# The router's work for finished batches placed inside the attention's steps, and w1 split there and passed through DRAM

## The chip, the cores and the metric

The kernel runs on one core of a Trainium2 chip. The metric is the device time of one execution in microseconds (us), lower is better. An engine is named as in the profile: PE (TensorE matmuls), PEld (its weight loads), DVE (VectorE), ACT (ScalarE), POOL (GpSimd), SP (SyncE, which here only starts DMAs).

## What is computed

Two layers over x of 8 batches x 512 tokens x 256. The part that matters is the second one: cross attention with 16 heads, and then a mixture of 8 experts in which every token goes to its two best.

```python
# L1_xattn: q from layernorm(x), k and v from the context
scores = jnp.einsum('bhid,bhjd->bhij', qh, k) * SCALE
out = jnp.einsum('bhij,bhjd->bhid', softmax(scores), v)
x = x + jnp.tanh(g_xattn[1]) * jnp.einsum('bte,de->btd', out, W0)
# L1_ffn, on layernorm(x)
router_logits = jnp.einsum('bsd,de->bse', x, gate_w)
top_logits, top_idx = jax.lax.top_k(router_logits, TOP_K)      # TOP_K = 2
top_w = jax.nn.softmax(top_logits, axis=-1)
h = jax.nn.silu(jnp.einsum('bsd,edf->ebsf', x, w1))            # 8 experts, 256 -> 512
y = jnp.einsum('ebsf,efd->ebsd', h, w2)                        # 512 -> 256
x = x + jnp.tanh(g_ffn[1]) * jnp.einsum('ebsd,bse->bsd', y, combine)
```

## The kernel before

The program is a row of phases, each a block in which every engine has its own hand-written instruction list; a phase ends when all engines have ended their lists. Nothing but that written order and the semaphores in it sets the order of the work. The phases of this document are, in order, `attention_phase` (L1373), `router_phase` (L1867), `experts_phase` (L2167) and `combine_phase` (L2361).

**Attention.** 64 steps: step s is head pair p = s % 8 of batch b = s // 8. The engines' lists are written for one batch (`body`), run once for batch 0, then twice per turn of a hardware loop (`Fori`) of three turns for batches 1 to 6, then once for batch 7. A step works on four query tiles m = 0..3. For each, PE makes the scores of both heads (`scores`), DVE takes the row maximum (`row_max`), ACT the exponentials and their sums (`exponents`), DVE the reciprocal of the sums (`invert`), POOL multiplies by it (`divide`), PE transposes the probabilities (`turn`) and DVE and ACT copy them out of PSUM (`copy_turned`). PE then multiplies the previous step's probabilities by v (`weigh_v`, 32 matmuls) and by w0 (`output`), and DVE adds the result to x (`add_out`). One PSUM bank, `jp` (tile `at_proj`), holds the q projection of the next step (`project_q`); ACT and DVE split it into a high and a low part, `q_high` and `q_low` (tile `at_q_stack`), and `q_low` raises the semaphore `q_lo`, after which `jp` is free. In the same bank PE transposes the normalized x of the next batch (`turn_xn`), one half in step p = 5 and the other in p = 6; `xn_high` and `xn_low` read it.

DVE's list of one step, in order: row_max(0), invert(3 of the step before), copy_turned, invert(0), copy_turned, add_out, row_max(1), row_max(2), then a **slot** in which the next batch's norm is made in pieces (p = 0 to 4), then invert(1), copy_turned, q_low, row_max(3), invert(2), copy_turned, add_out. PE's list: scores(0), project_q, turn(2), output, scores(1), turn(3), scores(2), turn(0), weigh_v, scores(3), turn(1), output. This order matters below: what stands in DVE's slot comes before q_low, and what PE does in `jp` between weigh_v and scores(3) waits for q_low.

**Router.** For each batch: layernorm of x, transposes, ACT's copies, 16 small matmuls with gate_w, then a chain of small DVE operations (top two, masks, counts, ranks by two matmuls, row numbers), and on POOL eight indirect DMAs of 128 rows each, four for the first choice and four for the second, which scatter the normalized rows into the DRAM buffer `expert_in`. Before the second four, POOL adds B*S to each row's own number, which is sent along, and so waits until the first four have landed. Beside that SP loads w1 per expert, ACT and DVE split it into `w1_hi` and `w1_lo`, and SP loads w2 as one DMA. When all counts are known, SP also writes a padding tile behind each expert's rows (`pads_ready`, L1934) and DVE makes the table of blocks.

**Experts.** 71 blocks of 128 rows in a loop; the first loads wait for the end of the router phase.

## Time and profile before

| | us |
|---|---|
| device time, median of 3 runs | 1930.54 (1929.03 to 1930.66) |
| the profiled execution | 1934.07 |
| its span in the trace | 1932.3 |
| attention phase, first DVE work to last add_out | about 540 to 1479.6 |
| router phase, to PE's first expert matmul | 1479.9 to 1607.1 |
| expert blocks | 1607.1 to 1885.8 |
| combine and store | 1885.8 to 1932.3 |
| PE, DVE, ACT, POOL busy | 86%, 65%, 50%, 47% |

The stages were told apart by the lines of the code in the timeline. The shares of busy time are means over all stages; in the attention PE is busy nearly all the time, in the router nobody is. The profiled execution is 3.5 us slower than the median.

### The profile page before, as it was taken

What the parts mean: (1) busy time and instruction counts of PE and PEld (TensorE: products, weight loads), DVE (VectorE), ACT (ScalarE), POOL (GpSimd) and SP (SyncE); (2) the same over time, 40 slices, a digit from 0 to 9 for tenths busy, and PEclk for the clock granted to TensorE, in tenths of its full rate; (3) what the DMA queues carried; (4) which work ended last, traced back from release to release, by engine and by line L of the source; (5) the groups of instructions that cost most, each with busy time, mean ns of one, the idle gap of its engine ahead of it and who ended that gap; (6) DMA issues with size and microseconds to landing.
All of it is one profiled execution on the core that took longest, in us unless ns stands there. A gap on an engine that the chain in (4) does not pass through costs nothing. (4 is left out here: it accounts for less than half of the span.)

```text
span 1932.3 us, 36652 instructions
## 1 busy us (share of the span) xinstructions
PE 1654.0 (86%) x10234; PEld 1321.8 (68%) x10251; DVE 1253.4 (65%) x2844; ACT 959.6 (50%) x2076; POOL 906.4 (47%) x1039
## 2 busy tenths in 40 slices
PE   5576639999979999999999999999997527999990
PEld 3376627777757787777777777787875525888880
DVE  5556746767557777777878777777775752444435
ACT  2244336666556667666667666666664211222220
POOL 2023254444256566665666656566662671222220
PEclk9787669999989999999999999999998557999995
DMA  6355134444442122222222222222210361222218
GB/s 232 89 123 115 39 106 154 164 148 163 150 141 87 59 72 79 72 89 74 68 65 78 72 79 83 67 71 73 72 50 23 118 226 58 71 65 71 71 60 263
DMA packets 115821, 191.13 MB, mean 99 GB/s; under 512 B 13200, under 2 KB 57360, under 8 KB 113360
## 3 DMA queue, kind: packets, MB, share of 16 engines
q1 hardware_dynamic: 104384, 167.29, 28.1%
q0 software_dynamic: 6480, 17.74, 2.5%
q10 hardware_dynamic: 4800, 4.20, 0.7%
q8 instruction: 75, 1.23, 0.3%
q14 instruction: 82, 0.67, 0.1%
HBM read 130.22 MB, written 58.89 MB: 98 GB/s over the span
## 5 line engine op out<-in xcount | busy, mean ns | idle before, releaser
L1796 POOL TENSOR_SCALAR xnT<-xnT,at_inverse_sums 128x512 f32<-128x512 f32 x512 | 349.1, 696 | 337.8 <-DVE at_inverse_sums L1682 334.4
L1511 PE MATMUL at_turned<-ident,xnT 128*128 128x128 f32 x2048 | 267.6, 274 | 1.3 <-POOL xnT L1796 1.0
L1511 PEld LDWEIGHTS at_turned<-ident,xnT 128*128 128x128 f32 x2048 | 240.6, 141 | 37.5 <-POOL xnT L1796 3.8
L1616 ACT ACTIVATE xnT<-at_scores_b,at_neg_max 128x512 f32<-128x512 f32 x256 | 176.6, 690 | 123.1 <-DVE at_neg_max L1688 120.8
L1688 DVE TENSOR_REDUCE at_neg_max<-at_scores_b 128x1 f32<-128x512 f32 x256 | 175.0, 684 | 39.8 <-PE at_scores_b L1503 33.8
L1616 ACT ACTIVATE xnT<-at_scores_a,at_neg_max 128x512 f32<-128x512 f32 x256 | 175.2, 685 | 0.0
L1688 DVE TENSOR_REDUCE at_neg_max<-at_scores_a 128x1 f32<-128x512 f32 x256 | 174.3, 681 | 0.0
L2235 POOL DMA_INDIRECT expert_result<-ex_y,ex_result_numbers x71 | 68.3, 962 | 220.5 <-DVE ex_result_numbers L2340 167.7
L1810 POOL TENSOR_TENSOR at_k_lo_twice<-at_k_raw,at_k_hi_twice 128x512 fp32r<-128x512 f32 x128 | 161.6, 1284 | 0.2 <-POOL at_k_hi_twice L1804 0.2
L2315 ACT ACTIVATE ex_hidden<-ex_h_psum 128x512 f32<-128x512 f32 x71 | 42.4, 597 | 208.0 <-PE ex_h_psum L2266 208.0
L1502 PE MATMUL at_scores_b<-at_k_hi_twice,at_q_stack 128*128 128x512 f32 x256 | 136.1, 532 | 6.5 <-issue 3.8
L1695 DVE COPY at_probs_T<-at_turned 128x512 f32<-128x512 f32 x128 | 87.2, 681 | 82.5 <-PE at_turned L1511 82.5
L1695 DVE COPY xnT<-at_turned 128x512 f32<-128x512 f32 x128 | 87.2, 681 | 78.2 <-PE at_turned L1511 78.2
L2282 PE MATMUL ex_y_psum<-route_w,ex_hidden_T 128*128 x568 | 134.9, 380 | 0.9 <-DVE ex_hidden_T L2330 0.9
L1534 PE MATMUL at_out<-at_w,at_o_T 128*128 128x256 f32 x512 | 132.0, 380 | 1.5 <-DVE x_res L1703 0.8
L1524 PE MATMUL at_out<-at_probs_T,at_v 128*64 128x256 f32 x1024 | 117.6, 382 | 1.1 <-DVE x_res L1703 1.1
L1524 PE MATMUL at_out<-xnT,at_v 128*64 128x256 f32 x1024 | 117.6, 382 | 0.0
L1624 ACT ACTIVATE at_probs_T<-at_turned 128x512 f32<-128x512 f32 x128 | 76.5, 597 | 75.3 <-PE at_turned L1511 75.3
L1624 ACT ACTIVATE xnT<-at_turned 128x512 f32<-128x512 f32 x128 | 76.3, 596 | 71.0 <-PE at_turned L1511 70.7
L2282 PEld LDWEIGHTS ex_y_psum<-route_w,ex_hidden_T 128*128 128x128 f32 x568 | 102.9, 191 | 12.3 <-issue 1.1
L1703 DVE SCALAR_TENSOR_TENSOR x_res<-at_out,tanh_gates,x_res 128x512 f32 (+1 forms) x128 | 95.5, 746 | 14.0 <-PE at_out L1534 8.7
L2325 DVE TENSOR_TENSOR ex_rows_T_lo<-ex_rows_turned,ex_rows_T_hi 128x256 fp32r<-128x256 f32 x71 | 30.2, 425 | 114.2 <-ACT ex_rows_T_hi L2308 114.2
(292 smaller groups left out, 3822.0 us busy)
## 6 DMA issues: line engine op xcount, KB each, us to landing
at_k_raw<-k_rows SPq DMA_DIRECT2D x256, 128.0 KB, 2.7
v_rows<-bn_v_out SPq DMA_DIRECT2D x32, 512.0 KB, 2.8
k_rows<-bn_k_out SPq DMA_DIRECT2D x32, 512.0 KB, 2.9
at_w_q<-wq_halves SPq DMA_DIRECT2D x64, 256.0 KB, 2.9
at_v<-v_rows SPq DMA_DIRECT2D x16, 1024.0 KB, 4.8
ex_rows<-expert_in SPq DMA_DIRECT2D x72, 128.5 KB, 2.1
gate_raw_weights<-M_rows SPq DMA_DIRECT2D x16, 512.0 KB, 6.3
x_res<-in_x SPq DMA_DIRECT2D x8, 512.0 KB, 5.2
```

The source lines that it names most:

```text
L1502: pe.matmul(bank[:], qs[:, u, hd, q], kh[:, u, hd, :], start=True, stop=False)
L1511: last = pe.transpose(tp[hd][:, j, :], pr[:, m, hd, j * P:(j + 1) * P], k.ident[:])
L1524: last = pe.matmul(op[HALVES[hd], g * 2 * P:(g + 1) * 2 * P], v[:, p // GP_, j, at:at + HD], pT[p % 2][:, g, hd, j, :], start=(j == 0), st ...
L1534: last = pe.matmul(op[:, t * D:(t + 1) * D], oT[:, (2 * g + t) * P:(2 * g + t + 1) * P], w0[:, p, :], start=True, stop=True)
L1616: act.activation(pr[:, m, hd, :], bank[:], ACT.Exp, bias=nmax[:, m, hd:hd + 1], accum_out=sums[:, m, hd:hd + 1]).then_inc(exped, 1)
L1624: act.activation(pT[u][:, m // 2, 0, :, at], tp[0][:], ACT.Copy).then_inc(a_copied, 1)
L1688: dve.tensor_reduce(nmax[:, m, hd:hd + 1], bank[:], AX.X, ALU.max, negate=True).then_inc(maxed, 1)
L1695: dve.tensor_copy(pT[u][:, m // 2, 1, :, at], tp[1][:]).then_inc(b_copied, 1)
L1703: dve.scalar_tensor_tensor(out=xs, in0=op[:].rearrange("p (t e) -> p t e", t=2), scalar=k.tg[:, 2:3], in1=xs, op0=ALU.mult, op1=ALU.add).t ...
L1796: pool.tensor_scalar(pr[:, m, hd, :], pr[:, m, hd, :], rinv[:, m, hd:hd + 1], 1.0, ALU.mult, ALU.mult).then_inc(normed, 1)
L1810: last = pool.tensor_tensor(kl[:, u, hd, :], kr[:, u, hd, :], kh[:, u, hd, :].bitcast(F32), ALU.subtract)
L2282: last = pe.matmul(yp[u][:], hT[:, u, f, :], ro.w2[:, bass.ds(e, 1), f, :], start=(f == 0), stop=(f == FC - 1))
```

## The change

1. The attention's loop is gone: all eight batches are written out, with constant wait values.
2. The router's work for a batch r is put into the attention's steps. In the body of batch r + 1: statistics in DVE's slot of p = 1, the mean and variance in p = 2, POOL's inverse deviation and DVE's normalize in p = 3, PE's transposes in p = 4 (half ahead of scores(3), half behind turn(1)), the logits in p = 7. In the body of batch r + 2: the two best in DVE's slot of p = 0, the counts in p = 1 and then PE's ranks, the row numbers in p = 2, POOL's scatters of the first choice in p = 3 and 4 (two each) and of the second in p = 6 and 7. Transposes, logits and ranks all use the bank `jp` and wait for `q_lo`.
3. The attention's own norm for the next batch moves to p = 4 (all statistics, 4 tiles) and p = 5; its two transposes both go to p = 6, the second behind turn(1), with its xn_low behind copy_turned.
4. w1: per batch SP loads one expert's w1 (p = 2), ACT makes the high part (p = 5), POOL the low part (p = 6 and 7, 128x512 each), and SP stores both to a DRAM buffer `w1_halves`. The router phase loads both halves and w2, three DMAs of 512 KB per expert, 24 in all; before, it loaded w1 and w2 once, 8 x 512 KB and 4096 KB.
5. What is left of the router phase: the logits of batch 6, everything of batch 7, 16 scatters instead of 64, the block table, the padding.

The rows are normalized straight into the tile that is scattered, so ACT's copies of them (L2041) are gone. The tiles of `RouterState` hold two batches' rows.

```diff
-            body(0, 0, True, False)
-            with eng.Fori(0, (B - 2) // 2) as i:
-                body(2 * i + 1, 1, False, False)
-                body(2 * i + 2, 0, False, False)
-            body(B - 1, 1, False, True)
+            for b in range(B):
+                body(b, b % 2)
+        def flags(b):
+            return b == 0, b == B - 1, b >= 1, b >= 2      # first, last, r1, r2
...
 # SP
+                        if p == 2:
+                            if not first:
+                                sp.wait_ge(rt.w1_out, 32 * b)
+                            load_w1(b)
+                        if p == 7:
+                            store_w1(b)
...
 # PE
+                def turn_rows(r, w, c, s):
+                    if c == 0:
+                        pe.wait_ge(rt.normed, r + 1)
+                        pe.wait_ge(q_lo, s + 2)
+                    else:
+                        pe.wait_ge(rt.copied, DC * r + 1)
...
+                def make_logits(r, s):
+                    pe.wait_ge(rt.copied, DC * r + 2)
+                    pe.wait_ge(q_lo, s + 2)
...
+                def ranks(r, s):
+                    pe.wait_ge(rt.step, RS * r + 11)
+                    pe.wait_ge(q_lo, s + 2)
...
                             weigh_v(b1, p1, s - 1)
-                        if p in (5, 6) and not last:
+                        if p == 1 and r2:
+                            ranks(b - 2, s)
+                        if p == 4 and r1:
+                            turn_rows(b - 1, 1 - w, 0, s)
+                        if p == 6 and not last:
                             pe.wait_ge(q_lo, s + 2)
-                            turn_xn(b + 1, p - 5, jp[:])
+                            turn_xn(b + 1, 0, jp[:])
+                        if p == 7 and r1 and not last:
+                            make_logits(b - 1, s)
                         scores(s, p, 3)
                         turn(n + 1, 1)
+                        if p == 4 and r1:
+                            turn_rows(b - 1, 1 - w, 1, s)
+                        if p == 6 and not last:
+                            pe.wait_ge(xn_lo, DC * (b + 1) + 1)
+                            turn_xn(b + 1, 1, jp[:])
...
 # DVE, between row_max(n + 2, 2) and invert(n + 1, 1)
+                        if p == 0 and r2:
+                            row.best_two(b - 2)
+                        if p == 1:
+                            if r2:
+                                row.count(b - 2)
+                            if r1:
+                                row.statistics(b - 1)
+                        if p == 2:
+                            if r1:
+                                row.aggregate(b - 1)
+                            if r2:
+                                row.slots(b - 2)
+                        if p == 3 and r1:
+                            row.normalize(b - 1)
+                        if p == 4 and not last:
+                            token_stats(b + 1, range(NT))
+                            mean_and_var(b + 1)
+                        if p == 5 and not last:
+                            normalize(b + 1, range(NT))
                         invert(n + 1, 1)
                         copy_turned(n, 0, u, s)
                         if not (last and p == PAIRS - 1):
                             q_low(s + 1, 1 - u)
+                        if p == 6 and not last:
+                            xn_low(b + 1, 0, 1 - w, jp[:])
                         row_max(n + 3, 3)
                         invert(n + 2, 2)
                         copy_turned(n + 1, 1, u, s)
+                        if p == 6 and not last:
+                            xn_low(b + 1, 1, 1 - w, jp[:])
+                        if p == 1 and r2:
+                            row.places(b - 2, jp[:, 0:NT * NE])
+                        if p == 7 and r1 and not last:
+                            row.take_logits(b - 1, jp[:, 0:NT * NE])
...
 # POOL
                             divide(n - 1, 3)
+                        if p == 3 and r1:
+                            send.inverse_deviation(b - 1)
+                            send.renumber(b - 1)
+                        if p == 5 and not last:
+                            inverse_deviation(b + 1)
                         divide(n, 0)
+                        if r2 and p in (3, 4):
+                            send.first(b - 2, (2 * (p - 3), 2 * (p - 3) + 1))
+                        if r2 and p == 5:
+                            send.shift(b - 2)
+                        if r2 and p in (6, 7):
+                            send.second(b - 2, (2 * (p - 6), 2 * (p - 6) + 1))
                             k_low(s + 1, 1 - u)
                         divide(n + 1, 1)
+                        if p in (6, 7):
+                            w1_lo(b, p - 6)
                         divide(n + 2, 2)
...
 # router phase, SP and POOL (L = 7)
+                for e in range(NE):
+                    for h, w in enumerate((ro.w1_hi, ro.w1_lo)):
+                        sp.dma_start(w[:, e, :, :].bitcast(F32), rt.w1_halves[e, h, :, :, :]).then_inc(ro.w_in, 16)
+                    sp.dma_start(ro.w2[:, e, :, :], d["w2"][e].rearrange("(c p) n -> p c n", p=P)).then_inc(ro.w_in, 16)
+                sp.wait_ge(blank, BLANK)
...
+                send.first(L - 1, range(NT))
+                send.shift(L - 1)
+                send.second(L - 1, range(NT))
+                send.first(L, range(NT))
+                send.shift(L)
+                send.second(L, range(NT))
```

`shift` waits until the first four scatters of its batch have landed and then adds B*S to the row numbers; `renumber` does the like when the tile is taken for the batch after next.

DVE's list in step p = 1, from row_max(2) to q_low, before:

```order
L1688 TENSOR_REDUCE at_neg_max<-at_scores_b 128x1 [waits at_scored]
L1688 TENSOR_REDUCE at_neg_max<-at_scores_a 128x1 [waits at_scored]
L1708 BN_STATS at_stats<-x_res 128x6 x2
L1682 RECIPROCAL at_inverse_sums<-at_sums 128x2 [waits at_exped]
L1695 COPY at_probs_T<-at_turned 128x4x128 [waits at_turned]
L1675 SCALAR_TENSOR_TENSOR at_q_stack<-at_proj,at_q_stack 64x512 [waits at_q_hi]
L1675 SCALAR_TENSOR_TENSOR at_q_stack<-at_proj,at_q_stack 64x512
```

and in the changed kernel, in step p = 1 of batches 2 to 7:

```order
L1773 TENSOR_REDUCE at_neg_max<-at_scores_a 128x1 [waits at_scored]
L2083 TENSOR_TENSOR rt_earlier_tiles<-rt_earlier_tiles,rt_both_masks 128x8 [waits rt_step] x4
L2030 BN_STATS rt_stats<-x_res 128x6 [waits at_x_added,rt_step]
L2030 BN_STATS rt_stats<-x_res 128x6 x3
L1767 RECIPROCAL at_inverse_sums<-at_sums 128x2 [waits at_exped]
L1780 COPY at_probs_T<-at_turned 128x4x128 [waits at_turned]
L1760 SCALAR_TENSOR_TENSOR at_q_stack<-at_proj,at_q_stack 64x512 [waits at_q_hi]
L1760 SCALAR_TENSOR_TENSOR at_q_stack<-at_proj,at_q_stack 64x512
```

Four dependent additions and four statistics now stand ahead of the reciprocal, the copy and q_low, where two statistics stood.

PE's list in step p = 4 of batches 1 to 7 of the changed kernel, from weigh_v to the next step's projection (before, the rows with `rt_rows` and the wait for `rt_copied` were not there):

```order
L1546 MATMUL at_out<-at_probs_T,at_v 64x256 x15
L1567 MATMUL at_proj<-ident,rt_rows 128x128 [waits at_q_lo,rt_normed]
L1567 MATMUL at_proj<-ident,rt_rows 128x128 x3
L1524 MATMUL at_scores_b<-at_k_hi_twice,at_q_stack 128x512 [waits at_exped]
...
L1567 MATMUL at_proj<-ident,rt_rows 128x128 [waits rt_copied]
L1567 MATMUL at_proj<-ident,rt_rows 128x128 x3
L1556 MATMUL at_out<-at_w,at_o_T 128x256 [waits at_o_copied]
...
L1510 MATMUL at_proj<-at_xn_hi,at_w_q 128x512 [waits at_wq_in,rt_copied,at_q_lo]
```

Between weigh_v and scores(3) PE now waits for q_lo, which it did only in p = 5 and 6 before; in p = 1 the same wait stands ahead of the two rank matmuls:

```order
L1546 MATMUL at_out<-xnT,at_v 64x256 x15
L1582 MATMUL at_proj<-rt_both_masks,rt_earlier_partitions 128x32 [waits at_q_lo,rt_step]
L1583 MATMUL at_proj<-rt_earlier_tiles,rt_ones 128x32
L1524 MATMUL at_scores_b<-at_k_hi_twice,at_q_stack 128x512 [waits at_exped]
```

Two matmuls were added there, and with them the wait.

## Rows read from the trace of the kernel before

**Rows 1.** Stretches: span, busy us (instructions) of PE, PEld, DVE, ACT, POOL, PE clock, DMA share, GB/s.

```profile
1134.00:1466.00 332.00, 331.39 (x2221) 261.98 (x2220) 255.79 (x498) 224.43 (x543) 206.14 (x255) 1.00 0.22 67
1556.00:1576.00 20.00, 6.62 (x32) 5.85 (x32) 12.36 (x68) 3.20 (x5) 15.74 (x18) 0.50 0.97 330
```

**Rows 2.** Timeline, a plain attention step: start us, us, engine, line, [idle before, releaser].

```profile
1391.15 3.67 PE L1524 MATMUL at_out<-at_probs_T,at_v 128*64 128x256 f32 x32
...
1393.03 1.36 POOL L1796 TENSOR_SCALAR xnT<-xnT,at_inverse_sums 128x512 f32<-128x512 f32 x2 [1.86 <-DVE at_inverse_sums L1682]
...
1393.44 1.39 DVE L1675 SCALAR_TENSOR_TENSOR at_q_stack<-at_proj,at_q_stack 64x512 fp32r<-64x512 f32 x2
...
1394.75 0.50 PE L1502 MATMUL at_scores_b<-at_k_hi_twice,at_q_stack 128*128 128x512 f32 x1
...
1395.79 1.04 PE L1511 MATMUL at_turned<-ident,xnT 128*128 128x128 f32 x8
...
1405.29 3.67 PE L1524 MATMUL at_out<-xnT,at_v 128*64 128x256 f32 x32
```

**Rows 3.** Timeline, step 14 (p = 6), where PE transposes x.

```profile
755.05 3.67 PE L1524 MATMUL at_out<-at_probs_T,at_v 128*64 128x256 f32 x32
...
758.80 0.66 PE L1482 MATMUL at_proj<-ident,at_xn 128*128 128x128 f32 x4
...
759.21 0.48 PE L1502 MATMUL at_scores_b<-at_k_hi_twice,at_q_stack 128*128 128x512 f32 x1
...
762.88 1.09 PE L1488 MATMUL at_proj<-at_xn_hi,at_w_q 128*128 128x512 f32 x4
```

**Rows 4.** Timeline where the loop turns, then two stretches (columns as in Rows 1).

```profile
887.91 0.60 ACT L1630 ACTIVATE at_o_T<-at_out 128x512 f32<-128x512 f32 x1 [0.53 <-PE at_out L1524]
...
892.53 0.49 PE L1502 MATMUL at_scores_b<-at_k_hi_twice,at_q_stack 128*128 128x512 f32 x1 [1.89 <-issue]
...
905.79 0.60 ACT L1630 ACTIVATE at_o_T<-at_out 128x512 f32<-128x512 f32 x1 [0.51 <-PE at_out L1524]
894.10:897.40 3.30, 3.30 (x14) 2.81 (x13) 1.76 (x5) 1.45 (x4) 1.36 (x2) 0.50 0.51 147
528.00:536.00 8.00, 3.93 (x38) 2.96 (x37) 3.29 (x9) 3.89 (x4) 1.10 (x2) 1.00 0.45 164
```

**Rows 5.** Timeline of the router phase, engine by engine: DVE, PE, POOL, SP, PE.

```profile
1479.88 1.41 DVE L2056 BATCH_NORM_STATS2 ro_stats<-x_res 128x6 f32<-128x256 f32 x4 [0.33 <-PEq L1428]
...
1482.04 1.41 DVE L2056 BATCH_NORM_STATS2 ro_stats<-x_res 128x6 f32<-128x256 f32 x4
...
1493.95 0.37 DVE L2088 MAX8 ro_top<-ro_logits 128x8 f32<-128x8 f32 x4 [0.15 <-DVE ro_logits L2084]
...
1496.49 0.16 DVE L2102 TENSOR_TENSOR ro_earlier_tiles<-ro_earlier_tiles,ro_both_masks  x1 [0.18 <-DVE ro_both_masks L2100]
1489.99 3.58 PE L2010 MATMUL ro_logits_psum<-ro_gate_w,xnT 128*128 128x8 f32 x16 [2.20 <-ACT ro_rows L2041]
1484.26 1.05 POOL L1945 TENSOR_TENSOR ro_rstd<-ro_var_eps,neg_half 128x4 f32<-128x4 f32 x1 [0.89 <-DVE ro_var_eps L2062]
...
1500.57 1.46 POOL L1949 DMA_INDIRECT expert_in<-ro_rows,ro_in_row  x1 [11.85 <-DVE ro_in_row L2111]
...
1596.02 0.96 POOL L1949 DMA_INDIRECT expert_in<-ro_rows,ro_in_row  x1 [0.31 <-issue]
1556.63 11.75 SPq L1931 DMA_DIRECT2D expert_in<-ro_padding_rows  x1
...
1604.97 19.76 SPq L2209 DMA_DIRECT2D ex_rows<-expert_in  x8
1607.14 0.66 PE L2253 MATMUL ex_rows_turned<-ident,ex_rows 128*128 128x128 f32 x2 [35.07 <-DMA ex_rows<-expert_in]
```

**Rows 6.** DMA issues, 1527 to 1555 and 1556 to 1576: count, median us from issue to landing.

```profile
expert_in<-ro_rows,ro_in_row POOLq DMA_INDIRECT x20, 2.6
...
expert_in<-ro_rows,ro_in_row POOLq DMA_INDIRECT x15, 6.0
```

More of the change, by code:

```diff
@@ L1730, in normalize @@
                         last.then_inc(xn_ready, 1)
+                row = Routing(dve, k, rt, x_added)
                 def before():
@@ L1770, in body @@
                             q_low(s + 1, 1 - u)
+                        if p == 6 and not last:
+                            xn_low(b + 1, 0, 1 - w, jp[:])
                         row_max(n + 3, 3)
@@ L2025, in _, with ranks @@
-                turn(B - 1, 1)
-                ranks(B - 2, 0)
-                make_logits(B - 1, 1)
-                ranks(B - 1, 1)
-                pe.matmul(tp[0][:, 0:NE], ones[:], earlier[:, TT, :], start=True, stop=True).then_inc(counted, 1)
+                    last.then_inc(rt.logits, 1)
+                def ranks(r):
+                    pe.wait_ge(rt.step, RS * r + 11)
+                    pe.matmul(rp[r % 2][:], rt.tri[:], rt.both[:, NT * r:NT * (r + 1), :], start=True, stop=False)
+                    pe.matmul(rp[r % 2][:], rt.ones[:], rt.earlier[:, NT * r:NT * (r + 1), :],
+                              start=False, stop=True).then_inc(rt.ranked, 1)
@@ new lines, in _ @@
+                make_logits(L - 1)
+                pe.wait_ge(rt.normed, B)
+                for c in range(DC):
+                    for t in range(NT):
+                        last = pe.transpose(tp[c][:, t * P:(t + 1) * P], rt.rows[:, L % 2, t, c * P:(c + 1) * P], k.ident[:])
+                    last.then_inc(rt.turned, 1)
+                ranks(L - 1)
+                make_logits(L)
+                ranks(L)
+                pe.matmul(cp[:], rt.ones[:], rt.earlier[:, TT, :], start=True, stop=True).then_inc(counted, 1)
@@ L2045, in _ @@
-                act.wait_ge(r_step, RS * B)
-                act.activation(ex[:, 0, :], ex[:, 0, :], ACT.Exp).then_inc(exd, 1)
+                act.wait_ge(rt.logits, L)
+                for c in range(DC):
+                    act.wait_ge(rt.turned, DC * L + c + 1)
+                    act.activation(rt.xT[:, c, :], tp[c][:], ACT.Copy).then_inc(rt.copied, 1)
+                act.wait_ge(rt.step, RS * L + 4)
+                act.activation(rt.ex[:, 0, :], rt.ex[:, 0, :], ACT.Exp).then_inc(exd, 1)
@@ L2126, in _ @@
-                split(B - 2, 0)
-                route(B - 1, 1)
-                split(B - 1, 1)
+                row = Routing(dve, k, rt, None)
+                row.statistics(L)
+                row.aggregate(L)
+                row.take_logits(L - 1, lp[(L - 1) % 2][:])
+                row.best_two(L - 1)
+                row.normalize(L)
+                row.count(L - 1)
+                row.places(L - 1, rp[(L - 1) % 2][:])
+                row.slots(L - 1)
+                row.take_logits(L, lp[L % 2][:])
```

502 lines of the change are left out of this document (271 added, 231 removed).

## The prediction

> **What bounds the kernel now.** First the stretches. In [rows 1] PE is busy 331.39 of 332 us of the attention at full clock (1.00, the 2.4 GHz level). So in the attention whatever makes PE wait costs its full length, and what DVE, ACT or POOL do costs nothing until PE waits for it. In the router phase PE is busy a third of the time at clock 0.50 (1.2 GHz); POOL's scatters and the loads set the pace there, with the DMA engines at 0.97 and 330 GB/s while w2 comes in.
>
> Then the timeline of a plain step, to learn which wait is nearest. With W for the start of weigh_v, a step takes 1405.29 - 1391.15 = 14.14 us, and scores(3) stands at W + 3.60 [rows 2]. q_low is over at 1394.83, W + 3.68; a matmul that waits for it can start at W + 3.75 ([rows 3], 758.80 - 755.05). So q_low has about no slack against a matmul between weigh_v and scores(3): every microsecond X put into DVE's slot then delays PE by X. Against turn(1) there is more room. Its two halves need the two halves of divide(1); POOL ends the second at 1394.39, and PE comes to it 0.52 into turn(1), at 1396.31 [rows 2]: 1.9 us, less 0.1 for the semaphore, is **1.8 us of slack** for DVE work ahead of invert(1). POOL itself idles 1.86 us ahead of that divide, so it has 1.86 + 1.8 = 3.7 us for work of its own.
>
> **The attention, per step p.** The counts are of bodies in which it happens.
>
> p = 0, two best (6): MAX8 to the first addition is 1496.49 - 1493.95 - 0.18 = 2.36 us [rows 5]. That is 0.55 over the slack. 6 x 0.55 = **3.3**.
>
> p = 1, counts and statistics (6): four dependent additions at 0.16 + 0.17 of wait make 1.33 [rows 5]. Two of the four statistics, a group of 1.41 for four and 2.16 with mean and variance (1482.04 - 1479.88), stood there before; now there are four, and since PE now waits for q_low, all four count, about 1.33 (an estimate just under the 1.41 of the group; the two of before delayed q_low as well, but nobody waited for it then). So PE starts the rank matmuls at 3.75 + 2.66 and scores(3) after another 0.2: 6.6 in place of 3.6. 6 x 3.0 = **18.0**, each with a gap of some 2.9 us on PE.
>
> p = 2, mean and row numbers: some 1.65 us of small operations at 0.16 to 0.33 each; under 1.8, so **0**.
>
> p = 3, normalize, and on POOL the inverse deviation, renumbering and two scatters (6): 1.05 + 0.5 for the renumbering (an estimate: half as long as the inverse deviation) + 2 x 1.27 = 4.1 [rows 5], 0.4 over POOL's 3.7. **2.4**.
>
> p = 4, the attention's own four statistics with mean and variance in the slot, and the router's first transposes behind q_lo (6, and 1.2 for the two end bodies together): 3.75 + 2.16 + 0.41 (a half, 759.21 - 758.80 in [rows 3]) - 3.60 = 2.7; I take 2.6, since the last small operation doesn't precede the reciprocal in full. The second half adds 0.41 behind turn(1). 6 x 3.0 + 1.2 = **19.3**, with gaps of 2.3 us.
>
> p = 5: normalize 1.4 in the slot, nobody on PE waits for q_low now, where it did before: **0**.
>
> p = 6, both of the attention's transposes (7): the second xn_low follows copy_turned of tile 2, about W + 9.8, and project_q of the next step needs it, where it stood at 762.88 - 755.05 = 7.8 before [rows 3], with one transpose in each of two steps. I take a wait of 1.5 plus 0.55 + 0.41 of PE, less the 1.07 that both cost before. 7 x 1.4 = **9.8**.
>
> p = 7, logits (6): 16 matmuls, 3.58 us at half clock [rows 5], so 1.8 at full clock, and 0.1 of wait. 6 x 1.9 = **11.4**.
>
> The scatters in p = 4, 6 and 7 are 2.54 us of POOL, w1's low part (128x512 of two inputs) about as long as divide(1)'s two, 1.4 to 2: below 3.7 each, hidden by the room in front of turn(1) and turn(2). ACT's w1_hi, twice 128x512 and so by its copy of o_T 2 x 0.60 [rows 4], is hidden too, as ACT is busy 224 of 332 [rows 1].
>
> Sum: 3.3 + 18.0 + 2.4 + 19.3 + 9.8 + 11.4 = 64.2.
>
> **The loop.** The turn of the hardware loop costs 905.79 - 887.91 = 17.88 for a step of 14.14, and that again at the second turn, with 0.2 about each [rows 4]. Unrolled, these 2 x 4.0 = **8.0** go. Batch 0 and 7 are straight code already and keep 14.14.
>
> **The clock.** Behind the loop's gap of 1.89 us the clock was 0.50 for some 3 us; the turn costs 3.74, so **1.85** of it is slow matmuls, not the gap [rows 4]. A gap of 1.84 at 528.8 to 530.6 kept the clock at 1.00 [rows 4]. My 12 gaps of 2.3 and 2.9 are above both: I take that the clock falls behind each. 12 x 1.85 = **22.2**. The other end is zero.
>
> By the Trainium skill (TensorE: Matmul & The Clock Gate, "HAM oscillation — how this bites in real kernels") only idle gaps longer than mine throttle the clock again. The row at 894 us, where it fell behind 1.89, speaks against it. By the row the attention is 22 longer, by the rule it is not; it is rival B.
>
> **Attention:** 64.2 - 8.0 + 22.2 = **+78.4**.
>
> **The router phase.** Before: 1479.88 to PE's first expert matmul at 1607.14, 127.3 us [rows 5]. After, from the end of the attention:
> logits of batch 6 at 2.2 and its two best begin at 2.5. From MAX8 to the first scatter is 1500.57 - 1493.95 = 6.6 [rows 5]; the normalize of batch 7 (1.4) and its transposes on a cold PE (0.5) come between: first scatter at 11.0. Four scatters of 1.27, and the last one's landing: 6.0 us from issue while w2 loads, 2.6 before that [rows 6]; I take 6.0, since the loads of w1 and w2 run through this time. So shift at 21.7, the second four end at 26.8, the first four of batch 7 at 32.2, landed and shifted at 37.8, the second four end at 42.9. From the last scatter to the load of ex_rows 1604.97 - 1596.98 = 8.0, to PE 2.2 [rows 5]: 53.1. Gain 127.3 - 53.1 = **74.2**. Landings of 2.6 would make it 81.
>
> The loads run beside this: 24 x 512 KB is 12.6 MB; at 330 GB/s [rows 1] 38 us, plus the scatters 2 MB and so some 44. Below the 50.9 at which the blocks' loads may start, but close: the padding writes stand behind w2 in SP's queue, as they did before (11.75 us of issue at 1556.63, [rows 5]). At 280 GB/s the loads take over and the gain is 68. That is an estimate: three streams, one of them 512 KB pieces read back from DRAM, are not in the trace.
>
> **The sum** against the profiled 1934.07: +78.4 - 74.2 = +4.2, so 1938.3. The median of the runs lies 3.5 below the profiled execution: **1935**. The change moves some 70 us of work from a phase where PE is idle into one where PE is the bound, where it was meant to hide behind PE; the waits for q_lo are what would keep it from hiding.
>
> **The rivals.**
> A. The sum as it stands, 1927 to 1943, for errors of 0.5 us in the six-fold terms. Chance 0.40.
> B. The clock stays at 1.00 behind gaps of 2.3 to 2.9. For: [rows 4], 1.84 without a fall; the Trainium skill as said. Against: the fall behind 1.89. 1935 - 22 = **1913**. Chance 0.25.
> C. Slower: the clock falls behind the seven waits of 1.5 us at p = 6 to 7 as well, 7 x 1.85 = 13, to **1948**. It decides where that gap comes above 1.84; for it: xn_low's place behind copy_turned, which I place to within 0.5 us. Or the loads at 280 GB/s make the router's gain 68, +6. Against: POOL and DVE are less busy around there. Chance 0.25.
> D. The scatters land in 2.6 us, since the loads are over sooner: 81 for 74.2, **1928**. Chance 0.10.
> The change not doing what it says: should the expected gain be hidden anyway, the router phase would keep its 127 us because w2's load ends it. It does not: w2's 4 MB begins after w1 is split, and the last scatter at 1596.02 comes long after [rows 5], so I give it nothing of its own.
>
> **Numbers.** A measurement of this kernel tells 0.2%, 3.9 us, from no change: faster is below 1926.7, slower above 1934.4. B is faster, D mostly the same, C slower; A is 0.08 faster, 0.15 same, 0.17 slower. That makes faster 0.35, same 0.22, slower 0.43. The range takes in B to C with their bounds: 1912 to 1955.
>
> **What would show it.** The distance of two copies of o_T (ACT) is 14.14 in a plain step. Right: 17.1 in p = 1 and p = 4, 19 where the clock falls; 15.6 in p = 6 to 7; 16.0 in p = 7; 14.14 at the former loop turns. The attention goes from 940 to 1018 us. Clock 0.50 for some 3 us behind p = 1 and p = 4, PE waiting for at_q_lo there. The router phase is 53 us, with POOL waiting some 6 us ahead of each shift. Wrong: no clock below 1.00 in the attention (B); a releaser of the first ex_rows load that is a load of w1 or w2 (C); waits of PE for something other than q_lo in the other steps, above all for POOL in p = 3, 6 and 7, where scatters or w1's low part could take longer beside DVE than the 0.96 + 0.31 of [rows 5].

## The result, and the profile after

| | before | after |
|---|---|---|
| device time, median of 12 runs each | 1930.49 | 1924.45 (1920.84 to 1929.45) |
| ratio, 95% interval | | 0.9974 (0.9964 to 0.9985) |
| the profiled execution, its span | 1934.07, 1932.3 | 1920.84, 1919.1 |
| first to last copy of o_T in the attention | 901.6 | 968.6 |
| last copy of o_T to PE's first expert matmul | 132.1 | 57.6 |

The change makes the kernel 0.26% faster, where 0.2% slower was forecast. The two halves of the sum stand beside each other: the attention got 67.0 us longer, the router phase 74.6 us shorter, which leaves -7.6. The profiled executions differ by 13.2; of the rest, 3.6 lie ahead of the attention and 2.0 behind the router phase, where the two programs are the same. In the 14 profiles of this study, of kernels with the same code up to there, the first copy of o_T comes between 567.9 and 576.1 us. Single times are therefore good to some 8 us, and below the terms are read from distances inside the attention; those of a step that an edit leaves alone agree to 0.05 us in most cases.

The stretches of [rows 1], after the change (same columns; the second line is taken where the loads run in the new router phase):

```profile
1134.00:1466.00 332.00, 313.36 (x2092) 248.10 (x2091) 256.06 (x573) 208.50 (x499) 223.33 (x269) 0.99 0.29 91
1564.00:1575.00 11.00, 0.00 (x0) 0.00 (x0) 4.25 (x12) 0.00 (x0) 7.28 (x8) 0.50 1.04 396
```

PE now idles 18.6 of the 332 us; before it idled 0.6. What it waits for, over the whole attention (line waited at, releaser, us in total, times, longest):

```profile
PE at_proj L1582 <- DVE at_q_stack L1760: 13.5, 6, 2.3
PE at_proj L1567 <- DVE at_q_stack L1760: 13.3, 7, 2.2
PE at_turned L1533 <- POOL xnT L1898: 9.2, 6, 1.6
PE at_proj L1510 <- issue: 8.4, 7, 1.2
```

The first two are the waits for q_low ahead of the ranks (p = 1) and of the router's transposes (p = 4), as forecast. The third, six waits for POOL's divide in p = 3, was named as a sign of being wrong, but not counted. The fourth is project_q behind the second xn_low (p = 6).

The distance of two copies of o_T is a step. ACT's rows for p = 1 to 5 of batch 2:

```profile
824.22 0.60 ACT L1706 ACTIVATE at_o_T<-at_out 128x512 f32<-128x512 f32 x1 [0.45 <-PE at_out L1546]
838.36 0.60 ACT L1706 ACTIVATE at_o_T<-at_out 128x512 f32<-128x512 f32 x1 [0.45 <-PE at_out L1546]
854.11 0.60 ACT L1706 ACTIVATE at_o_T<-at_out 128x512 f32<-128x512 f32 x1 [0.44 <-PE at_out L1546]
872.92 0.60 ACT L1706 ACTIVATE at_o_T<-at_out 128x512 f32<-128x512 f32 x1 [0.44 <-PE at_out L1546]
887.06 0.60 ACT L1706 ACTIVATE at_o_T<-at_out 128x512 f32<-128x512 f32 x1 [0.45 <-PE at_out L1546]
```

p = 2 is a plain 14.14, p = 3 takes 15.75 (16.2 in the batches after), p = 4 18.81, p = 5 again 14.14. All 63 distances together give the table, as time added to the attention:

| term | forecast | measured | how |
|---|---|---|---|
| p = 0, two best | 3.3 | 0.4 | 6 x 0.07 |
| p = 1, counts, statistics, ranks | 18.0 | 14.0 | 6 x 2.33, without a fall of the clock |
| p = 2 | 0 | 0 | |
| p = 3, normalize, scatters | 2.4 | 11.9 | 1.6 + 5 x 2.06 |
| p = 4, norm's statistics, transposes | 19.3 | 19.7 | 6 x 3.06 + 0.3 + 1.05 |
| p = 5 and 6, norm's transposes | 9.8 | 8.6 | 12.6 in p = 6, 4.0 won in p = 5 |
| p = 7, logits | 11.4 | 11.8 | 6 x 1.98 |
| the two loop turns | -8.0 | -7.5 | 3.74 + 3.72 |
| falls of the clock | 22.2 | 7.8 | 5 falls in 12 gaps, 1.5 to 1.6 each |
| sum | 78.4 | 66.7 | 67.0 by the outer distance |

Two gaps of the same length show what the clock does. The PE rows, then the 3.3 us behind a fall and behind none (columns as in [rows 1]):

```profile
730.14 0.79 PE L1567 MATMUL at_proj<-ident,rt_rows 128*128 128x128 f32 x4 [2.19 <-DVE at_q_stack L1760]
1236.06 0.63 PE L1567 MATMUL at_proj<-ident,rt_rows 128*128 128x128 f32 x4 [2.19 <-DVE at_q_stack L1760]
730.10:733.40 3.30, 3.26 (x13) 2.79 (x14) 1.38 (x2) 1.38 (x3) 0.00 (x0) 0.56 0.59 248
1236.10:1239.40 3.30, 3.30 (x23) 3.02 (x24) 2.04 (x4) 2.08 (x6) 0.52 (x1) 1.00 0.56 236
```

Both gaps are 2.19 us; behind the first the granted clock is 0.56 and PE starts 13 matmuls, behind the second it is 1.00 and PE starts 23.

In p = 3, step 27 (DVE's normalize, POOL's k_low and divide, then PE, which waits):

```profile
962.35 3.87 DVE L2049 TENSOR_SCALAR rt_rows<-x_res,rt_mean_var,rt_rstd 128x256 f32<-128x256 f32 x4
962.57 2.53 POOL L1912 TENSOR_TENSOR at_k_lo_twice<-at_k_raw,at_k_hi_twice 128x512 fp32r<-128x512 f32 x2
...
966.50 1.36 POOL L1898 TENSOR_SCALAR xnT<-xnT,at_inverse_sums 128x512 f32<-128x512 f32 x2 [1.41 <-DVE at_inverse_sums L1767]
967.25 1.32 PE L1533 MATMUL at_turned<-ident,xnT 128*128 128x128 f32 x8 [1.62 <-POOL xnT L1898]
```

The four normalize operations take 3.87 us, where the same four take 1.38 in the router phase. k_low runs beside them. PE waits for POOL's divide, and POOL waits 1.41 us for DVE's reciprocal, which stands behind the normalize: DVE is the late one, not POOL's own list.

The router phase (POOL, SP, PE; [rows 5] has the same places before):

```profile
1552.05 1.12 POOL L2144 DMA_INDIRECT expert_in<-rt_rows,rt_in_row  x1 [4.75 <-DVE rt_in_row L2100]
...
1562.93 0.20 POOL L2134 TENSOR_SCALAR rt_rows<-rt_rows 128x4 f32<-128x4 f32 x1 [5.97 <-DMA expert_in<-rt_rows,rt_in_row]
...
1579.05 0.19 POOL L2134 TENSOR_SCALAR rt_rows<-rt_rows 128x4 f32<-128x4 f32 x1 [5.64 <-DMA expert_in<-rt_rows,rt_in_row]
...
1583.36 0.96 POOL L2144 DMA_INDIRECT expert_in<-rt_rows,rt_in_row  x1 [0.30 <-issue]
1575.69 9.25 SPq L2212 DMA_DIRECT2D expert_in<-ro_padding_rows  x8
1593.32 18.30 SPq L2368 DMA_DIRECT2D ex_rows<-expert_in  x8
1595.90 0.66 PE L2412 MATMUL ex_rows_turned<-ident,ex_rows 128*128 128x128 f32 x2 [37.77 <-DMA ex_rows<-expert_in]
```

The last scatter has been issued at 1584.3 and SP's last padding write at 1584.9, and they land at 1590.8 and 1591.0: the scatters, and the padding behind the loads, end together. The loads themselves have landed by 1582.9.

### The profile page after: what moved, and what is told of

The parts are those of the page before. It is cut to its first block and busy times, and to the rows that moved or that the text cites. A ratio compares the mean times of both kernels' runs of the same rounds, so it can differ in the third digit from the quotient of the medians.

```text
span 1919.1 us, 33582 instructions
## 1 busy us (share of the span) xinstructions
PE 1644.6 (86%) x10234; PEld 1310.8 (68%) x10251; DVE 1250.5 (65%) x2836; ACT 950.5 (50%) x2068; POOL 923.8 (48%) x1064
## 5 line engine op out<-in xcount | busy, mean ns | idle before, releaser
L1533 PE MATMUL at_turned<-ident,xnT 128*128 128x128 f32 x2048 | 271.6, 275 | 10.1 <-POOL xnT L1898 9.7
L1788 DVE SCALAR_TENSOR_TENSOR x_res<-at_out,tanh_gates,x_res 128x512 f32<-128x512 f32 x128 | 95.2, 744 | 15.9 <-PE at_out L1556 14.5
```

The costliest lines, as they stand in the source:

```text
L1533: last = pe.transpose(tp[hd][:, j, :], pr[:, m, hd, j * P:(j + 1) * P], k.ident[:])
L1788: dve.scalar_tensor_tensor(out=xs, in0=op[:].rearrange("p (t e) -> p t e", t=2), scalar=k.tg[:, 2:3], in1=xs, op0=ALU.mult, op1=ALU.add).t ...
```

## The experiments

The edits are made to the changed kernel unless said otherwise. Where one time is given, it is a single profiled execution and is read by its step distances.

**The loop alone, written out in the kernel before.**

```diff
-            with eng.Fori(0, (B - 2) // 2) as i:
+            for i in range((B - 2) // 2):
```

> The kernel before with the attention's loop written out and nothing else changed. Theory: the two turns of the loop cost 3.74 and 3.72 us beyond a plain step, of which some 1.6 is matmuls at clock 0.50, and written out both go: attention 7.5 us shorter, every step p = 7 to 0 at 14.14, clock 1.00 all through, so 0.39% faster. Rival: straight code has to be fetched and gives part of it back in other steps (copies of o_T further apart than 14.14 somewhere in batches 1 to 6); then 0 to 4 us.

Measured: 1923.53 against 1929.32, ratio 0.9964 (0.9954 to 0.9975). The attention takes 893.3, 8.3 less. ACT's rows at the place where the loop turned:

```profile
885.35 0.60 ACT L1630 ACTIVATE at_o_T<-at_out 128x512 f32<-128x512 f32 x1 [0.44 <-PE at_out L1524]
899.50 0.60 ACT L1630 ACTIVATE at_o_T<-at_out 128x512 f32<-128x512 f32 x1 [0.45 <-PE at_out L1524]
```

14.15 stands where 17.88 stood [rows 4], no step got longer, no gap is left there, and the clock falls nowhere in the attention. This one edit gives as much as the whole change (0.9964 beside 0.9974, with intervals that overlap). So all the rest of the change, 75 us off the router phase and as much put onto the attention, comes out at about nothing. Of the 8.3 us, 7.5 are the two turns; the rest is that p = 5 and 6 take about 14.66 throughout, where some took up to 14.87.

**The scatters of p = 3 behind divide(1).**

```diff
-                        if r2 and p in (3, 4):
+                        if r2 and p == 4:
                             send.first(b - 2, (2 * (p - 3), 2 * (p - 3) + 1))
...
                         divide(n + 1, 1)
+                        if r2 and p == 3:
+                            send.first(b - 2, (0, 1))
```

> The changed kernel with the two scatters of step p = 3 behind divide(1) on POOL, so that k_low runs ahead of DVE's normalize of the router's rows as it did before. Theory: in p = 3 the normalize takes 3.87 us where it takes 1.38 elsewhere because it runs beside POOL's k_low (2.52 us, two inputs), which the scatters have pushed onto it. Then it goes back to about 1.4 us, PE's wait of 1.6 us for divide(1) goes, p = 3 takes 14.14 to 14.5 in place of 16.2, and the attention is 10 to 12 us shorter. Rival: the rows' tile or the scatters' reading of it makes it slow, not k_low; it stays above 3 us and p = 3 stays above 15.5.

The normalize by tile, changed kernel and then this one (count: shortest, median, longest in ns):

```profile
L2049 DVE TENSOR_SCALAR rt_rows<-x_res,rt_mean_var,rt_rstd x28: 399/403/2904, 711.7 to 1470.5; 128x256 f32<-128x256 f32 x28
```

```profile
L2051 DVE TENSOR_SCALAR rt_rows<-x_res,rt_mean_var,rt_rstd x29: 404/409/420, 714.4 to 1542.8; 128x256 f32<-128x256 f32 x29
```

One of a batch's four operations was held for up to 2.9 us; here none is longer than 0.42. Every p = 3 takes 14.13, so the whole 11.9 us came from the scatters ahead of k_low.

This edit takes both away from the normalize, k_low and the scatters, and so does not say which of the two held it. The traces do. In the changed kernel the held operation ends 0.16 us behind k_low's end in all six batches. And with the three edits together, further below, no scatter stands ahead, but k_low still reaches into the normalize:

```profile
953.48 2.52 POOL L1914 TENSOR_TENSOR at_k_lo_twice<-at_k_raw,at_k_hi_twice 128x512 fp32r<-128x512 f32 x2
...
955.29 1.83 DVE L2053 TENSOR_SCALAR rt_rows<-x_res,rt_mean_var,rt_rstd 128x256 f32<-128x256 f32 x4
```

The first of these four takes 0.86 us and again ends 0.15 behind k_low (956.15 and 956.00). Over all traces with the router's work in the attention this is so in 58 cases, 42 with the scatters ahead and 16 without. It is k_low that holds the normalize.

The attention got only 8.4 shorter, 960.2, because the clock fell 7 times in place of 5, behind gaps that this edit did not touch. The execution takes 1914.14.

**More work in the slot of p = 4.**

```diff
+        spare = sb("spare", [P, 6, 6])
...
                         if p == 4 and not last:
+                            for t in range(6):
+                                dve.bn_stats(spare[:, t, :], k.x[:, NT * (b + 1) + t % NT, :])
                             token_stats(b + 1, range(NT))
```

> The changed kernel with six more statistics, into a tile that nobody reads, in DVE's slot of p = 4: 2.1 us more ahead of q_low. Theory of the wait: PE's gap before the router's transposes goes from 2.2 to 4.3 us, p = 4 takes 2.1 us longer in batches 1 to 6; in batch 0 and (no statistics) batch 7 as before or by POOL's slack only. On the clock: if the length of the gap decides, it falls behind all six gaps of 4.3 us, p = 4 at 20.8 each; if where the gap lies in time decides, as the 5 of 12 suggest, it still stays up behind some of them, p = 4 at 19.3 there.

```profile
863.16 1.09 PE L1568 MATMUL at_proj<-ident,rt_rows 128*128 128x128 f32 x4 [4.15 <-DVE at_q_stack L1761]
```

The gap is 4.15 for 2.20: nearly all of the 2.1 us put ahead of q_low reaches PE. p = 4 takes 20.8 to 22.0, and the clock fell behind all six. Without a fall the step would be 17.20 + 1.95 = 19.15, so a fall behind these gaps costs 1.6 to 2.8 us, more than behind one of 2.2. The time is 1945.68.

**The ranks behind turn(1).**

```diff
-                        if p == 1 and r2:
-                            ranks(b - 2, s)
                         scores(s, p, 3)
                         turn(n + 1, 1)
+                        if p == 1 and r2:
+                            ranks(b - 2, s)
```

> The changed kernel with PE's two rank matmuls of p = 1 behind turn(1) instead of ahead of scores(3). Theory: the 2.3 us that p = 1 costs are PE's wait for q_low behind the counts and statistics; at the later place q_low is over, p = 1 takes 14.14 + 0.2 in place of 16.47, and no clock falls there: 12 to 15 us of the attention. Rival: DVE or POOL is then the next to be late (turn(1) needs divide(1), whose reciprocal stands behind the same 2.1 us of DVE work), with a wait of 1 us or more ahead of turn(1) or scores of the next step, p = 1 at 15.2 or more.

p = 1 takes 14.98 in all six batches, for 16.47 (17.98 in one). The same 2.1 us of DVE work, the two rank matmuls included, costs 0.84 there, between the 0.2 of the theory and the 1.06 of the rival; there is no gap ahead of the ranks any more. The attention takes 960.1 and the execution 1911.93.

**Half of the statistics out of p = 4.**

```diff
                         if p == 4 and not last:
-                            token_stats(b + 1, range(NT))
+                            token_stats(b + 1, (2, 3))
```

(the other two stand behind the row numbers in p = 2)

> The changed kernel with two of the four statistics of the attention's norm moved from DVE's slot of p = 4 into that of p = 2. Theory: 0.7 us less ahead of q_low in p = 4, so PE's gap goes from 2.2 to 1.5 us and p = 4 from 17.2 (without a fall of the clock) to 16.5; the slot of p = 2 then holds 2.3 us and that costs at most 0.1, as in p = 0. On the clock: behind gaps of 1.6 us it fell in 1 of 18 cases so far, so at most one or two of the six p = 4 should show a fall. Rival: if the clock falls behind a gap of 1.5 as often as behind one of 2.2 (about half), three or so fall, p = 4 at 18.1 there.

p = 4 takes 16.56 to 16.85, and no clock falls there, as the theory had it. p = 2 takes 14.6 in four batches, 0.46 more, where 0.1 was expected: the slack of 1.8 us is used up by 2.3. Three of the p = 1 and one p = 3 (18.01, behind a gap of 1.79) show a fall. The time, 1927.81, says little: this execution reached the attention 6.3 us later than the changed kernel's.

**Three edits together**: the scatters behind divide(1), the ranks behind turn(1), two statistics in p = 2 and two with the mean in p = 3.

> The changed kernel with three edits of the attention: the scatters of p = 3 behind divide(1), the rank matmuls of p = 1 behind turn(1), and all of the norm's statistics and the mean out of p = 4 (two statistics in p = 2, two and the mean in p = 3). Theory: PE's gaps for q_low and POOL go, so p = 1 takes 15.0, p = 3 14.1 to 14.6, p = 4 15.0, p = 6 and 7 stay at 16.54 and 16.1, and no clock falls. That is 968.6 - 12 (p 3) - 9 to 10 (p 1 with its falls) - 6 x 2.2 - 6 (p 4 with its falls) = about 927 of attention, and 1882 to 1886 us of time, 0.975 to 0.978 of before. Rival: the slot of p = 3 (normalize, two statistics, mean: 2.7 us) makes turn(1) late by 1 us or more, and the waits move there: attention 935 and more.

1895.84, ratio 0.9814 (0.9798 to 0.983). The attention takes 936.9, ten more than the theory and by the number the rival's (935 and more): p = 1 at 14.98 and p = 4 at 15.15 as expected, but p = 3 at 15.1 (2.6 us in its slot cost 1.0) and p = 2 at 14.6. One p = 7 takes 17.79. PE has no gap above 0.16 us there, but the 16 small logit matmuls; the stretch with these and the one behind it:

```profile
1140.80:1141.80 1.00, 1.00 (x10) 1.00 (x11) 0.00 (x0) 0.00 (x0) 0.67 (x1) 1.00 0.00 0
1142.80:1145.80 3.00, 3.00 (x14) 2.72 (x12) 1.74 (x5) 2.00 (x5) 1.70 (x3) 0.50 0.27 111
```

The clock is at 0.50 in the second, though PE's row says busy throughout in both. The rows show the fall and what PE did before it, not its cause.

**The scatters of batch 7 ahead of the shift of batch 6.**

```diff
                 send.first(L - 1, range(NT))
+                send.first(L, range(NT))
                 send.shift(L - 1)
                 send.second(L - 1, range(NT))
-                send.first(L, range(NT))
                 send.shift(L)
```

(the first scatters of batch 7 get a semaphore of their own)

> The changed kernel with POOL's list of the router phase in another order: the first four scatters of batch 7 ahead of the shift of batch 6, so that both waits for landed scatters (6.0 and 5.6 us) are filled. Theory: the last scatter is issued some 8 us earlier, at about 1576 in place of 1584, but the DMA engines are full (share 1.04) until about 1585 with the 12.6 MB of w1 and w2, and SP's padding stands behind those loads, so the first load of ex_rows comes at most 2 us earlier: the phase is bound by the DMA queues, and the 53 us that the sum of scatters gave agreed by accident. Rival: the chain of scatters binds, and the phase gets 6 to 8 us shorter.

From the last copy of o_T to the first expert matmul 56.4 for 57.6: 1.2 less. The scatters have landed 44.8 us after that copy (52.5 in the changed kernel), but SP's last padding write leaves the queue only after 47.6 us (46.6) and lands after 53.0. The padding behind the loads holds the phase here.

**This order, the three edits, and the padding ahead of the last three experts' weights.**

```diff
-                for e in range(NE):
+                for e in range(5):
                     load_w(e)
...
+                for e in range(5, NE):
+                    load_w(e)
                 sp.wait_ge(padded, 16 * (NE + 1))
```

> The three edits of the attention, with the other order of the scatters in the router phase, and SP's padding writes ahead of the weights of the last three experts. Theory: attention as with the three edits alone; in the router phase the padding no longer ends last and the scatters end early, so that expert loads may start when the padding and the scatters have landed, 3 to 8 us earlier than in the changed kernel; the bytes are the same, so PE may have to wait for the last weights for a part of that. Time 1876 to 1883 us. Rival: the weights of the last experts are what the first block's second layer waits for, and all of the gain is given back there: then the same time as with the three edits alone.

1896.8, ratio 0.9812 (0.9796 to 0.9829), the same as without it. The distance is 58.1 (58.9 with the three edits alone). Padding and scatters have landed after 49.0 us, and the first load of ex_rows is issued after 51.5 in place of 55.0, but the last weights land after 57.6, and PE's first matmul waits for them. So the rival held in its outcome, one place earlier than it had said: the gain is given back at the first matmul, not in the second layer.

**The router's transposes one place later.** On top of the three edits, with two statistics and the mean back in the slot of p = 4.

```diff
-                        if p == 4 and r1:
-                            turn_rows(b - 1, 1 - w, 0, s)
                         scores(s, p, 3)
                         turn(n + 1, 1)
                         if p == 4 and r1:
-                            turn_rows(b - 1, 1 - w, 1, s)
+                            turn_rows(b - 1, 1 - w, 0, s)
...
                             output(p1, s - 1, 0)
+                        if p == 4 and r1:
+                            turn_rows(b - 1, 1 - w, 1, s)
```

> As the three edits of the attention together, but with the router's two sets of transposes of p = 4 one place later on PE (behind turn(1) and behind output), which leaves room in DVE's slot of p = 4, and the last two statistics and the mean of the norm in that slot in place of p = 3. Theory: p = 3 goes from 15.1 to 14.2, p = 4 from 15.15 to 15.0 to 15.5, and the attention from 936.9 to 930 to 934. Rival: the second set then comes so late that the projection of the next step waits for its copy by ACT by 1 us or more, as in p = 6: p = 4 or p = 5 at 16.2 or more, and nothing is won.

1890.28, ratio 0.9798 (0.9782 to 0.9815). The attention takes 935.6. p = 3 is at 14.14, but p = 4 at 16.06: in PE's waits stands now

```profile
PE at_proj L1510 <- issue: 13.7, 14, 1.2
```

14 waits of project_q where there were 7, so the rival was right on p = 4, and what p = 3 won, p = 4 gave back. No clock fell in this execution.

**Without the loads of w1's low halves.** The matmuls take the high half in their place, so the kernel leaves out the low part of w1.

```diff
                     for h, w in enumerate((ro.w1_hi, ro.w1_lo)):
-                        sp.dma_start(w[:, e, :, :].bitcast(F32), rt.w1_halves[e, h, :, :, :]).then_inc(ro.w_in, 16)
+                        if h == 0:
+                            sp.dma_start(w[:, e, :, :].bitcast(F32), rt.w1_halves[e, h, :, :, :]).then_inc(ro.w_in, 16)
```

> The changed kernel without the eight loads of w1's low halves in the router phase (4.2 MB less of 12.6; the high half stands in for the low one in the matmuls, so this part of the computation is changed). Theory: the DMA engines bind the phase, so at about 390 GB/s it gets up to 10 us shorter: the padding leaves SP's queue earlier, and the scatters land sooner than in 6.6 us. From the last copy of o_T to PE's first expert matmul 57.6 before, 46 to 51 then. Rival: the chain of scatters binds by its own issue times; then the phase loses only what the two waits for landings get shorter, 57.6 to 53 or more.

```profile
1566.16 9.62 SPq L2213 DMA_DIRECT2D expert_in<-ro_padding_rows  x8
...
1592.56 9.59 SPq L2369 DMA_DIRECT2D ex_rows<-expert_in  x6
```

The padding is issued 1575.8 - 1541.5 = 34.3 us after the last copy of o_T, 12 earlier; the distance is 53.3, 4.3 less. The theory had 46 to 51, the rival 53 or more, so by the number the rival, the chain of scatters, held. Its reason did not: POOL's two waits are 5.6 and 6.5 us (6.0 and 5.6 before), and the last scatter is issued after 46.8 us in place of 46.0. What got shorter is its landing, after 48.6 in place of 52.5. With the other order of the scatters, where they were over early and the padding held the phase, this says that the two ends lie within some 4 us of each other: take one away, and the other is next.

**The norm's transposes in two steps again.** The first set behind turn(1) of p = 5, the second ahead of scores(3) of p = 6.

```diff
-                            turn_xn(b + 1, 0, jp[:])
+                            turn_xn(b + 1, 1, jp[:])
...
-                        if p == 6 and not last:
-                            pe.wait_ge(xn_lo, DC * (b + 1) + 1)
-                            turn_xn(b + 1, 1, jp[:])
+                        if p == 5 and not last:
+                            pe.wait_ge(q_lo, s + 2)
+                            turn_xn(b + 1, 0, jp[:])
```

(xn_high and xn_low move with their transposes, and project_q waits for the first set in p = 6)

> The changed kernel with the attention's two sets of transposes in two steps again: the first behind turn(1) of p = 5, the second ahead of scores(3) of p = 6. Theory: the 2.4 us of p = 6 are 0.9 of transposes and 1.5 of wait of project_q for the second xn_low; apart, p = 5 costs 0.5 to 1.0 and p = 6 0.5, so p = 5 at 14.6 to 15.2 and p = 6 at 14.65: 1 us less per batch, 7 us in all, less or more by where the clock falls. Rival: in p = 5 the projection then waits for xn_low in the same way, p = 5 at 15.5 or more, and p = 5 and 6 together take as long as now (30.7).

p = 5 takes 15.89 and p = 6 14.68, together 30.57 for 30.67. The rival held: a set of transposes behind turn(1) makes the next projection wait 1.1 us for its copy, in whichever step.

**The statistics spread, with the other order of the scatters.** Two in p = 0, one in p = 2, one and the mean in p = 3, and the scatters of p = 3 and the ranks moved as in the three edits.

```diff
+                        if p == 0 and not last:
+                            token_stats(b + 1, (0, 1))
...
+                            if not last:
+                                token_stats(b + 1, (2,))
...
-                        if p == 4 and not last:
-                            token_stats(b + 1, range(NT))
+                        if p == 3 and not last:
+                            token_stats(b + 1, (3,))
                             mean_and_var(b + 1)
```

> The changed kernel with the scatters of p = 3 behind divide(1), the ranks of p = 1 behind turn(1), the other order of the scatters in the router phase, and the statistics of the norm spread: two in p = 0, one in p = 2, one and the mean in p = 3, none in p = 4. Theory: DVE's slot is free up to about 2.3 us where PE doesn't wait for q_low, since p = 0 (1.9 us) cost 0.07 and p = 2 with 2.3 us cost 0.47, and p = 3 with 2.6 us cost 1.0. So p = 0 (2.6 us at most) at 14.4 to 15.1, p = 2 at 14.2, p = 3 at 14.4 to 14.7, p = 4 at 15.15 and p = 1 at 14.98, with no gap long enough for the clock to fall: attention 930 to 934, and about 1 us less in the router phase. Time 1888 to 1892 us, 0.978 to 0.980 of before. Rival: the same microseconds of DVE work cost the same wherever they stand, as they do ahead of q_low in p = 4; then attention 937 and more.

1890.51, ratio 0.9785 (0.9769 to 0.9802). The attention takes 938.7 where 930 to 934 was expected; by the number that is the rival's (937 and more). p = 0 costs 0.66 more than in the changed kernel, p = 2 0.15, p = 3 is at 14.8: 9 us in six batches, as much as before the spreading, and the clock fell in two p = 7. Per batch that is 1.5 us, for the 2.0 that the same work cost in p = 4 (17.20 there, 15.15 now), so part of it is hidden, but most of it is not. The router phase is 53.4, some 3 less than with the same order alone: the loads had landed after 45.3 us in place of 47.6, and the padding behind them after 50.2 in place of 53.0. Why the loads were faster is open.

## Why the prediction was wrong

**The clock, the step that failed.** The prediction took it that the clock falls behind each of the 12 gaps, 22.2 us. It fell behind 5, at 1.5 to 1.6 each: 7.8. Without these 14.4 the forecast is 1920.6, and its sign is right. The prediction's line between gaps of 1.84 and 1.89 came from the loop's two falls and one gap of 1.84 without, and it is no rule. Counted over the attention in the 14 profiles of this study (gap of PE, times, followed by clock below 1.00):

| gap, us | times | falls |
|---|---|---|
| 1.0 to 1.2 | 104 | 0 |
| 1.5 to 1.9 | 45 | 5 |
| 2.2 to 2.3 | 78 | 36 |
| 4.1 to 4.2 | 6 | 6 |

Which of the equal gaps are hit changes when something else shifts them in time: in the changed kernel p = 4 of batches 1 to 4 and p = 1 of batch 6, with the scatters moved p = 4 of batches 2, 4 and 6 and p = 1 of batches 2, 3, 5 and 7. What decides between two equal gaps is not shown. So each such gap has to be priced at its length and about half of a fall, some 0.8 us, with both ends in the range. The second of the rivals, no fall at all, was 7.8 too low in this term; the truth lay between it and the first.

The other misses of the attention, 9.5 too low in p = 3 and 6.9 too high in p = 0 and 1 among them, add up to only 2.7. That they nearly cancel was luck.

The rule of the Trainium skill that stood beside it (TensorE: Matmul & The Clock Gate, "HAM oscillation — how this bites in real kernels") is not borne out by these rows either: gaps it takes to be harmless were followed by a fall in 41 of 123 cases. The same page's section "What's actually happening" says that the hardware's sampling runs freely and isn't tied to the program, so that where the change of clock comes varies. That fits gaps of one length with two outcomes.

**p = 3, the term that was missed.** 2.4 forecast, 11.9 measured. The prediction counted POOL's time ahead of divide(1) and hid DVE's normalize at 1.38 under it. It named POOL in p = 3 as a place to look, but did not see that the scatters push k_low onto the normalize. With them elsewhere, both the long operation and the wait were gone. One tile of four took 2.90 us beside two k_low operations of 2.53 together, and ended 0.16 behind them.

The SBUF — State Buffer page of the Trainium skill says in "Who interferes with whom" that DVE and GpSimd share one port pair, that `tensor_scalar` is of a kind that can take it, when its operands allow, and that whichever of the two engines issues first gets the pair for its whole instruction while the other is fully blocked. The length of the hold agrees, 2.50 us over the usual 0.40, but it spans both of k_low's instructions; the recorded start of the held operation lies 0.22 us ahead of k_low's, so the rows do not show which came first, nor a port.

**p = 0 and p = 1, sized too high.** The two best take 1.9 us (in the new router phase from 1545.39 to 1547.30), not 2.36; the span read before held waits as well. The four counts run 0.74 in all, not 1.33. That is 6.9 us together, against the 9.5 missed in p = 3. Of p = 1, the shape was right: take the ranks away from behind q_low, and the cost falls from 2.33 to 0.84.

**p = 4, 5 to 6, 7 and the loop.** 19.3 for 19.7, 9.8 for 8.6, 11.4 for 11.8, 8.0 for 7.5. The dose of six statistics bears out that next to nothing ahead of q_low in p = 4 is hidden. In p = 6 the terms of the sum make 14.14 + 1.5 + 0.55 + 0.41 = 16.6, near the 16.54 measured; the 15.6 that the prediction names as a sign takes off there what was saved in p = 5.

**The router phase.** A gain of 74.2 forecast, 74.6 measured. POOL waited 5.97 and 5.64 us ahead of the shifts, near the 6 forecast. The working took the chain of scatters as the bound and put the end of the loads at 44 us, ahead of its 50.9. Counted like that, from the end of the attention at 1543.2, the loads have landed by 39.7, but the padding writes behind them in SP's queue land at 47.8 and the scatters at 47.6. So there are two bounds that end at the same place, and the 0.4 us of agreement owes something to that.

## What to carry to other kernels

When work is moved into a phase that one engine binds, look for the waits of that engine first: the same 2 us of DVE work cost 0.07 us in a step where PE waits for nothing behind it, 0.84 behind a wait with slack (two small matmuls included), and 2.1 or more (and at times 1.6 of slow clock) ahead of a semaphore that PE needs at once. Weigh each part of a change alone: here the written-out loop gave as much as the whole change, and the rest only paid once the three waits were removed or shortened (0.981 for 0.997). Before a transfer or an engine's work is taken to hide, ask what it pushes back on its own queue, and what that then runs beside.

## What the runs showed of the hardware

- A DVE `tensor_scalar` on SBUF that meets two two-input POOL operations is held until 0.15 to 0.16 us behind their end, in 58 of 58 cases: 2.90 us in place of 0.40.
- Whether the clock falls behind a gap of 2.2 us is open in advance (36 of 78), and a fall costs 1.5 to 1.6 us of a 14 us step; behind 4.15 us it fell six times of six, at 1.6 to 2.8 us.
- The clock also fell with no gap above 0.16 us on PE, five times in three kernels, in the step with 16 matmuls of 8 columns, for 1.65 us each.
- A turn of the hardware loop over a body of 16 steps costs 3.7 us on a full PE, half of it slow clock; the code written out cost nothing that can be seen.
